# Layer-0 edges: outer-product weights made stationary on two column halves, one batch a tile

### What is the reference?

```python
# xs, a0: [n, 64]   xv, a1: [n, 32, 3]
m0 = s @ Wm_ss * dist * INV8 + jnp.einsum('eui,ei->eu', v, r_vec) @ Wm_vv * (INV_SQRT3 * INV_SQRT32)
...
u0 = jnp.einsum('nu,nv,uvw->nw', xs, a0, Wu_ss) * INV64 + jnp.einsum('nui,nvi,uvw->nw', xv, a1, Wu_vv) * (INV_SQRT3 * INV32)
u1 = jnp.einsum('nu,nvi,uvw->nwi', xs, a1, Wu_sv) * INV_SQRT2048 + jnp.einsum('nui,nv,uvw->nwi', xv, a0, Wu_vs) * INV_SQRT2048
```

### What was edited?

The turned blocks of a whole tile are kept (`OT`, two tiles deep) and used one step later in one batch of 40 matmuls. In it the 128x64 blocks of weights are stationary and the turned blocks move, 128 columns each; even and odd blocks go to partitions 0 to 63 and 64 to 127 of the result. ScalarE copies that result (`U0T`), and one matmul with `I2` (two identities, one above the other) adds the two halves and turns them back. VectorE's first piece moves from the end of the step to before the reductions and reads `a0` where it stands in PSUM. The dot product of three components is no longer summed by GpSimd: its three products go through TensorE as 96 rows (`MC`, the weights three times). The phase is one step deeper.

```diff
             with nc.cleanup_on_exit(), ExitStack() as ph:
-                tag, LAST = "e0", 6
+                tag, LAST = "e0", 7
                 HALVES, PIECES = 10, 3
...
                     return ph.enter_context(nc.psum_tensor(f"{tag}_{name}", shape, F32))
-                e = EdgePhase(ph, tag, x, DST, SRC, x1, D, (EA4, EA16), (2, 3, 5, LAST), gathers=2)
+                e = EdgePhase(ph, tag, x, DST, SRC, x1, D, (EA4, EA16), (2, 3, 6, LAST), gathers=2)
                 norm = Norm(ph, tag, 2)
                 zero = sb("zero", [P, G * D])
-                Zm, ZmT, CT = sb("Zm", [P, 2, 544]), sb("ZmT", [P, 2, 4, P]), sb("CT", [V, P])
-                VR, VD = sb("VR", [P, 3, V]), sb("VD", [P, V])
+                Zm, ZmT, CT = sb("Zm", [P, 2, 608]), sb("ZmT", [P, 2, 4, P]), sb("CT", [96, P])
                 XA, XAT, U = sb("XA", [P, NB, 2, S]), sb("XAT", [P, 2, P]), sb("U", [P, 1024])
...
                 ak = sb("ak", [P, NB, 3, S])
-                outer_p, outer_t, outer_d, outer_v = sb("outer_p", [P, PIECES, 1024]), sb("outer_t", [P, 2, 512]), sb("outer_d", [P, 1024]), sb("outer_v", [P, 3, 1024])
+                outer_p, outer_d, outer_v = sb("outer_p", [P, PIECES, 1024]), sb("outer_d", [P, 1024]), sb("outer_v", [P, 3, 1024])
+                OT = sb("OT", [P, 2, HALVES, 4, P])
+                MC, I2, U0T = sb("MC", [96, S]), sb("I2", [P, S]), sb("U0T", [P, P])
                 prod = sb("prod", [P, 3, 2048])
...
                 q = {m: sem(f"{tag}_{m}") for m in (
-                    "zero_set", "zm_pool", "zm_act", "vr", "vr1", "zm_turned", "c_turned", "zmt_out", "ct_out", "message", "a_out",
-                    "xa_turned", "xat_out", "maps_laid", "maps", "products", "u1", "piece", "dve_piece", "vv_product", "vv_part", "vv_sum", "half_turned", "half_out", "half_used",
-                    "u0")}
+                    "zero_set", "zm_pool", "zm_act", "zm_turned", "c_turned", "zmt_out", "ct_out", "message", "a_out",
+                    "xa_turned", "xat_out", "laid", "maps", "products", "u1", "piece", "dve_piece", "vv_product", "vv_part", "vv_sum",
+                    "half_turned", "half_out", "used", "ut_out", "folded", "u0")}
                 t3_zero, pe_passed = sem("t3_zero"), sem("e0_pe_passed")
...
                                 piece(t, j)
-                        t_ = tile(6)
+                        t_ = tile(7)
                         if t_:
...
                             pool.wait_ge(e.ea_in[t.slot], (t.turn + 1) * 16)
-                            if positive(t.n):
-                                pool.wait_ge(q["zm_pool"], t.n)
                             z = Zm[0:n, b % 2, :]
                             zi = z[:, P:512].rearrange("p (i c) -> p i c", i=3)
-                            nc.gpsimd.tensor_tensor(VR[0:n], zi[:, :, 96:P], repeat(e.EA[0:n, b, 0:3], 2, V), ALU.mult).then_inc(q["vr"], 1)
-                            pool.wait_ge(q["vr"], t.n + 1)
-                            nc.gpsimd.tensor_tensor(VD[0:n], VR[0:n, 0], VR[0:n, 1], ALU.add).then_inc(q["vr1"], 1)
-                            pool.wait_ge(q["vr1"], t.n + 1)
-                            nc.gpsimd.tensor_tensor(z[:, 512:544], VD[0:n], VR[0:n, 2], ALU.add).then_inc(q["zm_pool"], 1)
+                            nc.gpsimd.tensor_tensor(z[:, 512:608].rearrange("p (i v) -> p i v", i=3), zi[:, :, 96:P],
+                                                    repeat(e.EA[0:n, b, 0:3], 2, V), ALU.mult).then_inc(q["zm_pool"], 1)
                     sweep(pool, tiles, full_tiles, last_edges, LAST, step)
...
                         act.wait_ge(q["half_turned"], t.n * HALVES + (h + 1))
-                        if positive(t.n * HALVES + (h - 1)):
-                            act.wait_ge(q["half_used"], t.n * HALVES + (h - 1))
-                        nc.scalar.copy(outer_t[:, h % 2, :].rearrange("p (c q) -> p c q", c=4)[:, :, 0:n],
+                        if h == 0:
+                            if positive(t.n - 1):
+                                act.wait_ge(q["used"], t.n - 1)
+                        nc.scalar.copy(OT[:, t.slot % 2, h, :, 0:n],
                                        psZ[:, (h + 1) % 2, :].rearrange("p (c q) -> p c q", c=4)[:, :, 0:n]).then_inc(q["half_out"], 1)
                     def step(tile):
-                        t4_, t5_ = tile(4), tile(5)
+                        t4_, t5_, t6_ = tile(4), tile(5), tile(6)
                         if t4_:
...
                             act.wait_ge(q["c_turned"], t4_.n + 1)
-                            nc.scalar.copy(CT[:, 0:n], psM[0:V, 0:n]).then_inc(q["ct_out"], 1)
+                            nc.scalar.copy(CT[:, 0:n], psM[0:96, 0:n]).then_inc(q["ct_out"], 1)
                         if t5_:
...
                                 .then_inc(q["a_out"], 1)
+                        if t6_:
+                            n = t6_.rows
+                            act.wait_ge(q["used"], t6_.n + 1)
+                            if positive(t6_.n):
+                                act.wait_ge(q["folded"], t6_.n)
+                            nc.scalar.copy(U0T[:, 0:n], psU[:, 0:n]).then_inc(q["ut_out"], 1)
                         if t5_:
...
                             nc.scalar.copy(XAT[:, b, 0:n], psM[:, P:P + n]).then_inc(q["xat_out"], 1)
+                        if t6_:
+                            n, b = t6_.rows, t6_.slot
+                            act.wait_ge(q["folded"], t6_.n + 1)
+                            if positive((t6_.n - (NB - 1)) * 16):
+                                act.wait_ge(e.added, (t6_.n - (NB - 1)) * 16)
+                            nc.scalar.copy(e.R[0:n, b, 0:S], psU[0:n, P:P + S]).then_inc(q["u0"], 1)
                         if t5_:
...
                                 half(t5_, h)
-                            n, b = t5_.rows, t5_.slot
-                            act.wait_ge(q["half_used"], (t5_.n + 1) * HALVES)
-                            if positive((t5_.n - (NB - 1)) * 16):
-                                act.wait_ge(e.added, (t5_.n - (NB - 1)) * 16)
-                            nc.scalar.copy(e.R[0:n, b, 0:S], psU[0:n, 0:S]).then_inc(q["u0"], 1)
                     sweep(act, tiles, full_tiles, last_edges, LAST, step)
...
                     wvv = w("u_vv").rearrange("p (c n) -> p c n", n=S)
+                    pe.wait_ge(q["laid"], 6)
                     def turn(t, h):
...
                         tr.then_inc(q["half_turned"], 1)
-                    def use(t, h):
+                    def use(t):
                         n = t.rows
-                        pe.wait_ge(q["half_out"], t.n * HALVES + (h + 1))
-                        if h == 0:
-                            if positive(t.n):
-                                pe.wait_ge(q["u0"], t.n)
-                        for c in range(4):
-                            weights = wss[:, 4 * h + c, :] if h < 8 else wvv[:, 4 * (h % 2) + c, :]
-                            mm = nc.tensor.matmul(psU[0:n, 0:S], outer_t[:, h % 2, c * P:c * P + n], weights,
-                                                  start=(h == 0 and c == 0), stop=(h == HALVES - 1 and c == 3))
-                        mm.then_inc(q["half_used"], 1)
-                    def step(tile):
-                        t4_, t5_ = tile(4), tile(5)
+                        pe.wait_ge(q["half_out"], (t.n + 1) * HALVES)
+                        if positive(t.n):
+                            pe.wait_ge(q["u0"], t.n)
+                        for h in range(HALVES):
+                            for c in range(4):
+                                weights = wss[:, 4 * h + c, :] if h < 8 else wvv[:, 4 * (h % 2) + c, :]
+                                rows = slice(S * (c % 2), S * (c % 2) + S)
+                                mm = nc.tensor.matmul(psU[rows, 0:n], weights, OT[:, t.slot % 2, h, c, 0:n],
+                                                      start=(h == 0 and c < 2), stop=(h == HALVES - 1 and c >= 2))
+                        mm.then_inc(q["used"], 1)
+                    def step(tile):
+                        t4_, t5_, t6_ = tile(4), tile(5), tile(6)
                         if t4_:
...
                                 pe.wait_ge(q["xat_out"], t4_.n)
-                            nc.tensor.matmul(psM[0:V, 0:n], z[:, 512:544], eq, start=True, stop=True).then_inc(q["c_turned"], 1)
+                            nc.tensor.matmul(psM[0:96, 0:n], z[:, 512:608], eq, start=True, stop=True).then_inc(q["c_turned"], 1)
                         if t5_:
...
                             turn(t5_, 1)
-                            use(t5_, 0)
                         if t4_:
...
                             nc.tensor.matmul(psM[0:n, 2 * P:2 * P + S], ZmT[:, b % 2, 0, 0:n], w("m_a"), start=True, stop=False)
-                            nc.tensor.matmul(psM[0:n, 2 * P:2 * P + S], CT[:, 0:n], w("m_c"), start=False, stop=True)
```

(42 more changed lines are left out.)

### What does the profiler show before the change?

The page is one execution under the profiler, slowest core; times in us unless marked ns, Lnnn a source line. Parts: engine busy times, 40 slices in busy tenths (PEclk is TensorE's granted clock), DMA queues, the critical chain, the costliest instruction groups (busy, mean ns, idle before and its releaser), DMA issues. The chain is left out here.

```text
span 5874.6 us, 119405 instructions
## 1 busy us (share of the span) xinstructions
PE 4580.0 (78%) x29114; PEld 4126.4 (70%) x29114; DVE 4643.3 (79%) x13646; ACT 2847.7 (48%) x8235; POOL 3315.7 (56%) x3142
## 2 busy tenths in 40 slices
PE   5767998889989889889687888466688847775777
PEld 4666887778878778778666887366678837665666
DVE  6887998888888888889777876699943357776998
ACT  5664544433444434345598554466622223333665
POOL 1114876656877766659301777566645557774322
PEclk8676988877988887779899887566667668887998
DMA  8995111111111111111265443577734323334555
GB/s 200 195 193 121 32 32 27 25 26 24 32 31 28 28 27 25 26 25 17 92 223 180 62 60 51 182 245 244 229 69 54 54 32 42 42 41 112 190 195 173
DMA packets 673527, 541.49 MB, mean 92 GB/s; under 512 B 357300, under 2 KB 527612, under 8 KB 672942
## 3 DMA queue, kind: packets, MB, share of 16 engines
q1 hardware_dynamic: 587166, 463.39, 28.5%
q0 software_dynamic: 86032, 73.97, 8.8%
HBM read 291.83 MB, written 245.21 MB: 91 GB/s over the span
## 5 line engine op out<-in xcount | busy, mean ns | idle before, releaser
L308 ACT ACTIVATE d_H<-d_X,d_shift,d_rstd 128x96 f32<-128x96 f32 (+2 forms) x2352 | 905.4, 463 | 545.1 <-DVE d_shift L303 543.5
L1794 PE MATMUL e_psU<-W,e_outer_t 128*128 128x64 f32 x7840 | 1117.6, 294 | 20.3 <-ACT e_outer_t L1679 19.9
L1794 PEld LDWEIGHTS e_psU<-W,e_outer_t 128*128 128x128 f32 x7840 | 1086.0, 215 | 45.6 <-ACT e_outer_t L1679 45.6
L1679 ACT COPY e_outer_t<-e_psZ 128x512 f32<-128x512 f32 (+1 forms) x980 | 564.3, 583 | 734.2 <-PE e_psZ L1783 726.2
L489 PE MATMUL d_psV<-K,d_H 128*96 128x128 f32 (+1 forms) x1568 | 316.4, 337 | 596.8 <-ACT d_H L308 594.0
L698 POOL DMA_INDIRECT e_X<-x,e_index x392 | 400.7, 1022 | 520.2 <-DMA e_index<-idx 358.7
L489 PEld LDWEIGHTS d_psV<-K,d_H 128*96 128x96 f32 (+1 forms) x1568 | 192.5, 151 | 680.3 <-ACT d_H L308 539.3
L1900 DVE TENSOR_REDUCE e_R<-e_prod 128x32 f32<-128x2048 f32 x294 | 653.5, 2279 | 2.0 <-issue 0.5
L1888 DVE TENSOR_TENSOR e_prod<-e_T,e_ak 128x2048 f32<-128x2048 f32 x294 | 654.3, 2279 | 0.0
L1653 POOL TENSOR_TENSOR e_outer_v<-e_ak 128x1024 f32<-128x1024 f32 x294 | 608.9, 2479 | 0.0
L1630 POOL TENSOR_TENSOR e_outer_p<-e_XA 128x1024 f32<-128x1024 f32 x294 | 561.7, 1944 | 3.3 <-PE e_psZ L1783 1.5
(11 more groups left out here) (229 smaller groups left out, 11853.1 us busy)
## 6 DMA issues: line engine op xcount, KB each, us to landing
d_X<-x SPq DMA_DIRECT2D x388, 320.0 KB, 6.6
x<-d_Y SPq DMA_DIRECT2D x194, 320.0 KB, 8.0
p<-d_Y SPq DMA_DIRECT2D x97, 384.0 KB
d_Pt<-p SPq DMA_DIRECT2D x97, 384.0 KB
t<-e_zero SPq DMA_DIRECT2D x97, 320.0 KB
d_T<-t SPq DMA_DIRECT2D x97, 320.0 KB
out<-d_Y SPq DMA_DIRECT2D x97, 320.0 KB
e_EQ<-same SPq DMA_DIRECT2D x388, 64.0 KB
```

The costliest lines, as they stand in the source:

```text
L308: return nc.scalar.activation(out_ap, in_ap, ACT.Relu, bias=self.shift[0:n, b, q:q + 1], scale=self.rstd[0:n, b, q:q + 1])
L1679: nc.scalar.copy(outer_t[:, h % 2, :].rearrange("p (c q) -> p c q", c=4)[:, :, 0:n], psZ[:, (h + 1) % 2, :].rearrange("p (c q) -> p c q", ...
L1794: mm = nc.tensor.matmul(psU[0:n, 0:S], outer_t[:, h % 2, c * P:c * P + n], weights, start=(h == 0 and c == 0), stop=(h == HALVES - 1 and c ...
```

### How long did it take before?

| quantity | value |
| --- | --- |
| time, median of three runs | 5828.39 us |
| time, lowest to highest | 5760.64 to 5919.13 us |
| profiled execution, own time | 5876.49 us |
| its span | 5874.6 us |
| mean granted TensorE clock | 0.802 |
| TensorE matmul busy | 4580.0 us (78%) |
| TensorE weight load busy | 4126.4 us (70%) |
| VectorE busy | 4643.3 us (79%) |
| ScalarE busy | 2847.7 us (48%) |
| GpSimd busy | 3315.7 us (56%) |

### What did the forecast say?

A ring through VectorE and TensorE was taken to close each layer-0 edge step. Opening it saves 3 us a tile, 98 x 3 = 294 us, less some 10 us for one more step: 5545 us, range 5400 to 5710.

### Faster or slower?

New time over old: 0.9347, so faster.

| quantity | before | after |
| --- | --- | --- |
| time, median | 5868.62 us (4 runs, 5760.64 to 5919.13) | 5414.57 us (4 runs, 5409.15 to 5425.09) |
| ratio to before | | 0.9347, 95% interval 0.925 to 0.9443 |
| span of the profiled execution | 5874.6 us | 5423.3 us |
| layer-0 edges, us a tile | 23.7 | 19.2 |

The last row is taken from the starts of the first and the last piece of VectorE, 97 tiles apart: (2835.4 - 532.8) / 97 before, (2383.9 - 518.5) / 97 after. Over 98 tiles the 4.5 us are 442 of the 451 us by which the two profiled spans differ. The ratio compares fast runs alone, which leaves 5828.39 and 5760.64 us of the four times before (mean 5794.5 us), so the saving is 379 us by the ratio and 454 us by the medians.

A forecast was written before the change was run, and what follows sets the result against it.

The forecast's parts named there:

- A ring of piece, turns, half 7 and root: Layer-0 edges: VectorE's piece, TensorE's turns and uses to half 7, ScalarE's root, then VectorE again close each step; opened at three places.
- the turns no longer wait for the uses: TensorE, layer-0 edges: third opening of that loop, together with the piece leaving the stretch between root and turn; no separate size.
- The piece falls from 3.74 to about 1.15 us: VectorE's first piece, layer-0 edges: reading PSUM cuts its mean 3.74 us to 1.15, saving VectorE 2.6 us a tile.
- The column halves overlap, and the batch takes about 7 us: TensorE's uses, layer-0 edges: 11.6 us a tile become 7 if both column halves overlap, as row halves do; 4.6 us saved.
- loads of 64 columns: TensorE's weight loads in the batch: a little over half the cost of 128 columns, while the moving side doubles to 128.
- VectorE then has 18.7 us of work a tile: VectorE, layer-0 edges: busy share 260 / 300 of 24.5 us, less 2.6 us for the piece, gives 18.7 us.
- Waits leave 21.5 us a tile, 3 us less than 24.5: Layer-0 edges: with VectorE's 18.7 us, TensorE's 17.2 us and waits, a tile takes 21.5 us, saving 294 us over 98.
- the new wait for the message: VectorE, before its moved piece: waits for that tile's message, behind the last turns and the message's own chain; no separate size.
- The other side: Column halves run serially, the batch stays 11 us ahead of turn 2, piece waits eat VectorE's gain: about 5800 us; no own chance.

### Why was the prediction right?

The prediction was 5545 us (5400 to 5710), and 5414.57 us was measured: inside the range, near its lower end. The forecast gain was 5828.39 - 5545 = 283 us and the measured one 5868.62 - 5414.57 = 454 us by the medians, 379 us by the ratio of 0.9347: right in the direction, too small in the size.

**The main cause.** In the kernel before, VectorE's product for the first 1024 outer products, its piece, has both operands in SBUF and runs at the same time as GpSimd's products, whose operands are in SBUF too. Then VectorE stands until GpSimd has ended all its instructions in a row: the piece took 7.15 us around 5.61 us of GpSimd in one step, 1.21 us at the shortest, 3.5 us in the mean. Of its 98 rows, 48 took 1.21 to 1.22 us and 50 took 2.07 to 7.29 us, and each of these 50 ended 1.08 to 1.09 us after an instruction of GpSimd ended. In the changed kernel it reads one operand from PSUM, and all 98 took 1.18 to 1.22 us, 96 of them with GpSimd's products running in part of that time. With this part alone (moved ahead of the reductions, read from PSUM, and waited for by TensorE) the kernel took 5597.89 us instead of 5874.55, 277 us less. With the whole change, but the moved piece reading SBUF, the kernel took 5911.58 us, and the piece 4.66 us: without the operand in PSUM the new place undoes all that the batch gives. A piece that reads PSUM at its old place was not run, so the 277 us belong to the operand and the place together. The Trainium skill, SBUF — State Buffer, section "Who interferes with whom", says that a `tensor_tensor` of VectorE with both inputs in SBUF contends with GpSimd's reads of SBUF, and that an instruction with at most one SBUF input does not, outside two-port modes, which a `tensor_tensor` does not have. The two kernels that differ in this operand alone agree, with 4.66 against 1.22 us.

VectorE's time accounts for the gain. Between 900 and 2100 us a tile fell from 1200 / 49 = 24.5 to 1200 / 62 = 19.4 us. Of these 5.1 us, 2.3 are the piece (3.55 to 1.22), 0.9 the first sum of the vector products, which had stood behind GpSimd too (2.08 to 1.22), and 1.8 its waits (2.9 us for the root before, 0.5 for the root and 0.6 for the message, which the piece multiplies, after).

**The second cause.** The batch of 40 matmuls (80 passes) on two column halves takes 4.7 us of TensorE a tile instead of the 11.6 of the uses, the matmuls that it replaces. Together with the 96-row dot product, which no run took apart from it, it is worth 141 us alone (5733.81 us), where VectorE standing behind GpSimd sets the pace; on top of the piece it is worth 5597.89 - 5414.57 = 183 us, since the piece alone leaves TensorE busy 280 of 300 us. The parts alone sum to 277 + 141 = 418 us, the whole change saved 454 us by the medians and 379 by the ratio; with intervals of 264 to 313 and 122 to 173 us for the parts, the sum and the whole do not differ clearly.

Point by point:

- *A ring of piece, turns, half 7 and root closes the step, and the change opens it.* Right as far as it goes. VectorE's wait for the root, ScalarE's step of the statistics behind half 7, fell from 2.9 to 0.5 us a tile. It fell to 48.2 / 53 = 0.9 us too with the batch alone, where the piece still closed the step; there the piece grew from 3.55 to 4.70 us and took back part of it. What it is worth that the turns no longer wait for the uses, no run took apart.
- *The piece falls from 3.74 to about 1.15 us.* Right (1.22 us). The prediction saw that products from PSUM are quick, but did not say why the piece was slow: it noted GpSimd beside it and did not see that VectorE stands until GpSimd has ended. So the price was right and the reason was missing, and it missed that the first sum of vector products had stood behind GpSimd too: 2.08 us before, 1.22 us after, with no change of its own.
- *The column halves overlap, and the batch takes about 7 us.* Right in kind, wrong in size: this is the term that was mis-sized. A pass took 57 ns (80 in 4.59 us at the full granted clock), so that the batch saved 6.9 us of TensorE a tile and not 4.6. It priced loads of 64 columns at a little over half of 128, but the width of the loads is not what made the batch short: a stream of 80 loads went at 4.35 / 80 = 54 ns a load on two column halves and at 8.71 / 80 = 109 ns on one, not far from the 121 ns of the old uses with 128 columns. With all of the batch on one column half the 80 passes took 8.95 us and the kernel 5665.16 us.
- *VectorE then has 18.7 us of work a tile.* Measured: 277.66 / 300 x 19.2 = 17.8 us in the means over 900 to 2100 us. The 0.9 us between them are the first sum's.
- *Waits leave 21.5 us a tile, 3 us less than 24.5.* Too careful. VectorE's idle time is 22.3 / 300 x 19.2 = 1.4 us a tile where 21.5 - 18.7 = 2.8 us was allowed, and the new wait for the message is 0.6 us of it. The tile went from 23.7 us (the mean of the stage; 24.5 us was one stretch of it) to 19.2.
- *The other side: halves in series and waits on the piece end at 5800 us.* Even on one column half the kernel took 5665.16 us, faster than before by 3.7%. What does cost the whole gain is the piece at its new place with both operands in SBUF (5911.58 us): it stands behind GpSimd, and TensorE waits for it.

### What carries over to other kernels?

Where VectorE and GpSimd work at the same time, look at the shortest, the median and the longest time of one VectorE instruction, not at its mean. Here they were 1.21, 2.27 and 7.29 us for the same work, and the long ones ended 1.09 us after GpSimd did: that is standing and not work. Reading one operand where it already stands in PSUM removed it here and, together with the move, was worth 277 us; in the whole change, moving the instruction without that lost the whole gain (5911.58 us, where leaving it at its old place took 5733.81). A batch of small stationary blocks pays when neighbours go to different column halves (4.59 against 8.95 us); gathered into one block on one half, it ended at 5665.16 us, 67 us above the uses spread between the turns (5597.89 us with the piece changed alone).

### What did the runs show of the hardware?

VectorE's instruction was held over three GpSimd instructions in a row (5.6 us of the 7.15), not over one: no gap between them let it in. The Trainium skill, SBUF — State Buffer, section "SBUF: two separate sides", says that whichever of the two starts first gets their shared port pair for the whole instruction, and that the other fully blocks. In three steps with a long piece (7.15, 7.20 and 7.57 us) VectorE's row starts 0.26 to 0.49 us before GpSimd's, and yet VectorE is the one that stands; GpSimd's spans are rough, so these rows do not settle the order.

TensorE's clock fell in the same steps. In the kernel before, stretches of two steps with a long piece (length in us; busy us and instructions of TensorE, its weight loads, VectorE, ScalarE and GpSimd; granted clock; DMA share and GB/s):

```profile
1100.00:1105.00 5.00, 4.45 (x41) 4.31 (x40) 4.01 (x4) 2.16 (x5) 4.67 (x4) 1.00 0.38 115
1105.00:1110.00 5.00, 2.33 (x10) 1.97 (x10) 5.00 (x2) 0.15 (x1) 4.83 (x4) 0.58 0.04 7
...
1130.00:1135.00 5.00, 2.37 (x12) 1.86 (x11) 5.00 (x3) 1.55 (x4) 4.83 (x3) 0.81 0.07 3
1135.00:1140.00 5.00, 5.00 (x25) 4.77 (x24) 4.84 (x5) 0.70 (x4) 4.89 (x3) 0.50 0.12 14
```

In the timeline of the second step (start, length, engine, operation [idle before <-releaser]):

```profile
1125.52 7.19 DVE L1924 TENSOR_TENSOR e_outer_d<-e_XA 128x1024 f32<-128x1024 f32 x1
...
1132.85 1.79 PE L1783 MATMUL e_psZ<-K,e_outer_d 128*128 128x128 f32 x8 [2.63 <-DVE e_outer_d L1924]
...
1139.66 1.81 PE L1794 MATMUL e_psU<-W,e_outer_t 128*128 128x64 f32 x8
```

TensorE is busy for less than half of the second and the third line. In the third it waits 2.63 us for the piece; in the second it is idle for 3.21 us while the piece runs, but the trace does not show what it waited for. The granted clock falls from 1.00 to 0.58, and later from 0.81 to 0.50, the lower level of 1.2 GHz. The work of a slow stretch is then longer too: eight passes of the uses took 1.81 us from 1139.66 us on, and 1.00 us at the full clock. How much of the gain the higher clock of the changed kernel is (0.88 in the mean of its stretches from 600 to 2400 us, against 0.84 before) was not taken apart from the rest.
